# QKV's opening: the condition turned by TensorE, v's low parts on VectorE, products between turns

## The diff under test

The condition is loaded as two rows and turned by five transposes. b_ada's first two parts come in as a 65th row of the last slice of W_ada, against a row of ones in the silu. The two pairs of modulation rows are copied by VectorE and ScalarE, one pair each. The low parts of V's weights move from GpSimd to VectorE, between the chunk's splits. The first two hh are written by ScalarE straight from PSUM. The first four V products run slice by slice, in four PSUM tiles, between the turns of x. TensorE does transposes into a tile that nobody reads (idle) at several waits. Two of the QK weight stagings move to the tile xn, so that fewer loads wait. The preparation of the second chunk moves to later steps, and the later modulation starts two steps later, with W_ada's next columns asked for at p == 5 rather than at the next p == 0.

```diff
+    cT = sp[0][:, 0:2 * KT].rearrange("p (k b) -> p k b", b=2)
-    sq = wa0[2:5] + wa0[2:4]
+    sq = wa0[2:5] + [xf0[:, 0:2 * C], xf0[:, 2 * C:4 * C]]
+    def step(c, k):
+        if c:
+            return k
+        return k - 3 if 3 <= k < 6 else k - 2 if 7 <= k < 12 else -1
     def mod_step(c, f):
-        m = c * NF + f
-        return divmod(m, 10) if c <= HCH and m < 40 else (None, None)
+        m = c * NF + f - 2
+        return divmod(m, 10) if c <= HCH and 0 <= m < 40 else (None, None)
 # sync, modulation
+            if p == 5 and vi < 3:
+                e.wait_ge(s_am, vi + 1)
+                columns(vi + 1)
 # sync, begin
-            for b in range(2):
-                e.dma_start(cT[:, 0:4, b], cond[b, 0:512].rearrange("(k p) -> p k", p=128),
-                            allow_slow_non_contiguous=True).then_inc(s_cond, 16)
-            e.dma_start(cT[0:64, 4, :], cond[:, 512:576].rearrange("b p -> p b"),
-                        allow_slow_non_contiguous=True).then_inc(s_cond, 16)
+            e.dma_start(row[:, 0:C], cond[:, :]).then_inc(s_cond, 16)
...
+                    e.dma_start(wa0[4][64:65, :], b_ada[0:2 * C].rearrange("(o n) -> o n", o=1)).then_inc(s_wq[4], 16)
...
             for kt in range(KT):
-                if kt > 2:
-                    e.wait_ge(s_qlo, kt - 2)
-                elif kt == 2:
-                    e.wait_ge(s_vlo, KT - 1)
-                    load(1)
+                if kt == 3:
+                    e.wait_ge(s_tp, KT)
                 load_w(e, kt, QK, sq, s_wq)
+            e.wait_ge(s_vlo, KT - 1)
+            load(1)
+            e.wait_ge(s_qlo, 3)
+            columns(0)
 # tensor
+        def first_products():
+            pairs = [passes_t(wh, wl, wm, wr, hh[0], lo[0], slice(2 * C + u % 2 * HALF, 2 * C + (u % 2 + 1) * HALF),
+                              slice(u // 2 * 128, u // 2 * 128 + 128)) for u in range(4)]
+            for kt in range(KT):
+                if kt == 0:
+                    idle(8)
+                if kt < 3:
+                    prepare(0, 7 + kt)
+                if kt == 0:
+                    idle(4)
+                e.wait_ge(s_lo, kt + 1)
+                e.wait_ge(s_vhi, kt + 1)
+                e.wait_ge(s_vlo, kt + 1)
+                for u in range(4):
+                    for k in range(3 * kt, min(3 * kt + 3, 14)):
+                        w, a = pairs[u][k]
+                        ins = e.matmul(pm[u][:, 0:HALF], w, a, start=k == 0, stop=k == 13)
+                    if kt == KT - 1:
+                        ins.then_inc(s_mm, 1)
+        def idle(n):
+            for _ in range(n):
+                e.transpose(sp[1][:, 0:128], ident[:, :], ident[:, :])
 # tensor, first_modulation
+                if kt == 1:
+                    idle(12)
 # tensor, the start
-        e.wait_ge(s_sc, 4)
+        e.wait_ge(s_ident, 2)
+        idle(8)
+        e.wait_ge(s_cond, 16)
+        for kt in range(KT):
+            ins = e.transpose(cT[:, kt, :], row[:, kt * 128:kt * 128 + 128], ident[0:2, 0:2])
+        ins.then_inc(s_ct, 1)
+        idle(8)
+        e.wait_ge(s_sc, 5)
         first_modulation()
 # vector, first_modulation
-            for j in range(4):
-                r, o = 64 * (j // 2), (j % 2) * HALF
-                e.tensor_tensor(row0[r:r + 2, o:o + HALF], pm[j][r:r + 2, 0:HALF], bad0[r:r + 2, o:o + HALF],
-                                ALU.add).then_inc(s_row0, 1)
...
+            for j in range(2):
+                e.tensor_copy(row0[0:2, j * HALF:(j + 1) * HALF], pm[j][0:2, 0:HALF]).then_inc(s_row0, 1)
+            e.tensor_copy(row0[0:2, C:640], pm[1][0:2, HALF - 64:HALF]).then_inc(s_row0, 1)
 # vector
-        for n in range(5, 13):
-            prepare(0, n)
+        for kt in range(KT):
+            low(e, kt, V, sv, s_vhi, s_vlo)
+            prepare(0, 5 + kt)
+        low(e, 0, QK, sq, s_qhi, s_qlo)
...
-                    if c == 0:
-                        for kt in range(n, n + 1 if n < 3 else KT):
+                    if c == 0 and n:
+                        for kt in range(n if n == 1 else n + 1, n + 2):
                             low(e, kt, QK, sq, s_qhi, s_qlo)
 # scalar
+                if k < 2:
+                    e.activation(hh[0][:, kt, :], pt[j][:, :], ACT.Identity, bias=adaT[:, 0, kt, b:b + 1],
+                                 scale=adaT[:, 1, kt, b:b + 1]).then_inc(s_hh, 1)
...
+        first_modulation()
         for kt in range(KT):
             high(e, kt, V, sv, s_wv, s_vhi)
-        for n in range(5, 13):
-            prepare(0, n)
+            prepare(0, 5 + kt)
 # gpsimd
-        for kt in range(KT):
-            low(e, kt, V, sv, s_vhi, s_vlo)
```

More of the change, by code:

```diff
@@ L404, in phase_qkv @@
     xin = [A.sb(f"x{i}", [128, 4, C]) for i in range(2)]
-    cT = A.sb("cT", [128, KT, 2])
     ex = A.sb("ex", [128, KT, 2])
@@ L408, in phase_qkv @@
     rc = A.sb("rc", [128, KT, 2])
-    bad0 = A.sb("bad0", [66, C])
     row0 = A.sb("row0", [66, 640])
@@ L430, in phase_qkv @@
     s_x, s_wq, s_wv = A.sems("x", 2), A.sems("wq", KT), A.sems("wv", KT)
-    s_cond, s_bad0, s_ident, s_cz = A.sem("cond"), A.sem("bad0"), A.sem("ident"), A.sem("cz")
-    s_sc, s_am0, s_row0 = A.sem("sc"), A.sem("am0"), A.sem("row0")
+    s_cond, s_ident, s_cz = A.sem("cond"), A.sem("ident"), A.sem("cz")
+    s_ct, s_sc, s_am0, s_row0 = A.sem("ct"), A.sem("sc"), A.sem("am0"), A.sem("row0")
     s_vhi, s_vlo, s_qhi, s_qlo = A.sem("vhi"), A.sem("vlo"), A.sem("qhi"), A.sem("qlo")
@@ L447, in phase_qkv @@
     sv = [xin[1][:, t, :] for t in range(4)] + [tf2[:, :, :].rearrange("p i t -> p (i t)")[:, 0:C]]
-    sq = wa0[2:5] + wa0[2:4]
+    xf0 = xn[:, :, :].rearrange("p t c -> p (t c)")
+    sq = wa0[2:5] + [xf0[:, 0:2 * C], xf0[:, 2 * C:4 * C]]
     V, QK = slice(2 * C, 3 * C), slice(0, 2 * C)
@@ L459, in high @@
     def high(e, kt, cols, stg, s_w, s_hi):
-        e.wait_ge(s_w[kt], (16 if cols is QK else 0) + (16 if kt < 4 else 32))
+        e.wait_ge(s_w[kt], (2 if cols is QK else 1) * (16 if kt < 4 else 32))
         e.activation(wh[:, kt, cols] if kt < 4 else wm[:, cols], stg[kt], ACT.Copy).then_inc(s_hi, 1)
@@ L511, in load, with columns @@
                 s_x[c % 2], 16)
+        def columns(vi):
+            cs = slice(VS[vi] * C, (VS[vi] + 1) * C)
+            e.dma_start(wa[:, 0:4, :], W_ada[0:512, cs].rearrange("(k p) c -> p k c", p=128)).then_inc(s_wa, 16)
+            e.dma_start(wa[0:64, 4, :], W_ada[512:576, cs]).then_inc(s_wa, 16)
         def row_free(vi):
@@ L520, in modulation @@
             v = VS[vi]
[L521 to L528, removed]
+            if p == 5 and vi < 3:
+                e.wait_ge(s_am, vi + 1)
+                columns(vi + 1)
+            elif p == 0:
                 row_free(vi)
@@ L548, in begin @@
                     load(0)
-            for v in range(2):
-                e.dma_start(bad0[64 * v:64 * v + 2, :], b_ada[v * C:(v + 1) * C].partition_broadcast(2)).then_inc(s_bad0, 16)
+                elif kt == 3:
+                    e.dma_start(wa0[4][64:65, :], b_ada[0:2 * C].rearrange("(o n) -> o n", o=1)).then_inc(s_wq[4], 16)
             for kt in range(KT):
@@ L625, in sync @@
             e.wait_ge(s_wv[i], 16 if i < 4 else 32)
-            e.wait_ge(s_wq[i], 32 if i < 4 else 48)
-        e.wait_ge(s_cond, 48)
-        e.wait_ge(s_bad0, 32)
+            e.wait_ge(s_wq[i], 32 if i < 4 else 64)
+        e.wait_ge(s_cond, 16)
         e.wait_ge(s_bv, 32)
@@ L695, in product @@
             for k, (w, a) in enumerate(pairs):
[L696 to L700, removed]
+                if n == 8 and k % 3 == 0:
                     e.wait_ge(s_qhi, k // 3 + 1)
@@ L704, in product @@
             ins.then_inc(s_mm, 1)
+        def first_products():
[20 more added lines that the diff above has]
+                e.transpose(sp[1][:, 0:128], ident[:, :], ident[:, :])
         def first_modulation():
             for kt in range(KT):
-                n = 128 if kt < 4 else 64
-                e.wait_ge(s_wq[kt], 16)
+                if kt == 1:
+                    idle(12)
+                n = 128 if kt < 4 else 65
+                e.wait_ge(s_wq[kt], 16 if kt < 4 else 32)
                 for j in (0, 2, 1, 3):
@@ L728, in tensor @@
         turn_modulation()
-        for n in range(7, 13):
-            prepare(0, n)
         for c in range(NCH):
@@ L741, in tensor @@
                     max_rows()
-                if kind == "qk":
+                if (c, kind, n) == (0, "v", 0):
+                    first_products()
+                elif (c, kind, n) == (0, "v", 1):
+                    pass
+                elif kind == "qk":
                     product(c, 8 + n, passes(wh, wl, wm, wr, h, l, slice(n * 128, n * 128 + 128), slice(0, CH)),
@@ L750, in tensor @@
                 if c + 1 < NCH:
-                    prepare(c + 1, k)
+                    prepare(c + 1, step(c, k))
     def vector(e):
@@ L782, in prepare @@
                     e.wait_ge(s_mm, UN * (c - 1))
```

(25 more changed lines are left out.)

## The computation

```python
ada = silu(c) @ W_ada + b_ada
shift_msa, scale_msa, gate_msa, shift_mlp, scale_mlp, gate_mlp = split(ada, 6)
h = layernorm(x) * (1 + scale_msa) + shift_msa
x = x + gate_msa * attention(h, W_qkv, b_qkv, W_proj, b_proj)
h = layernorm(x) * (1 + scale_mlp) + shift_mlp
x = x + gate_mlp * (gelu(h @ W_fc1 + b_fc1) @ W_fc2 + b_fc2)
```

## Baseline

| what | us |
|---|---|
| median time | 3432.73 (3432.28 to 3433.08) |
| profiled execution, its own time | 3432.41 |
| its span | 3430.7 |
| TensorE (PE) busy | 3404.5 (99%) |
| VectorE (DVE) busy | 1980.5 (58%) |
| ScalarE (ACT) busy | 1487.3 (43%) |
| TensorE busy in 0 to 10, 10 to 20, 20 to 30 | 2.08, 7.39, 5.93 |
| granted clock in 20 to 30, 30 to 40, 50 to 60 | 0.59, 0.90, 0.87 |
| V matmuls, start to start, at the full clock | 0.13 |
| one cast on VectorE, 128x512; one subtraction | 0.41; 0.69 |
| rounding (ScalarE) and low part (VectorE) of QK weights, 128x1152 | 1.15; 1.35 |

### Its profile

One profiled execution on the slowest core, in us unless ns is written; L12 is line 12 of the kernel. 1 busy time (PEld: TensorE's weight loads), 2 busy tenths in 40 slices (PEclk: granted clock), 3 DMA queues, 4 the chain that ended last, 5 costly groups with the idle time before them and its releaser, 6 DMA issues. The chain is left out here.

```text
span 3430.7 us, 46549 instructions
## 1 busy us (share of the span) xinstructions
PE 3404.5 (99%) x16991; PEld 2279.7 (66%) x16991; DVE 1980.5 (58%) x3591; ACT 1487.3 (43%) x2788; POOL 368.9 (11%) x289
## 2 busy tenths in 40 slices
PE   8999999999999999999999999999999999999999
PEld 6888855454454554544545545447989989898988
DVE  5446567677676676776766767754643333433332
ACT  3223255566555555555555555566531111211110
POOL 1000010111100000001000000005710101000000
PEclk9999999999999999999999999999999999999999
DMA  6554431211212111121211112114851212321211
GB/s 211 176 168 143 136 95 30 61 45 42 56 31 55 30 48 37 30 56 33 51 33 40 45 30 55 31 34 143 276 173 51 80 48 92 124 85 45 77 53 53
DMA packets 133110, 265.89 MB, mean 78 GB/s; under 512 B 18628, under 2 KB 39876, under 8 KB 125972
## 3 DMA queue, kind: packets, MB, share of 16 engines
q1 hardware_dynamic: 132888, 262.91, 25.4%
HBM read 164.51 MB, written 97.26 MB: 76 GB/s over the span
## 5 line engine op out<-in xcount | busy, mean ns | idle before, releaser
L1213 DVE TENSOR_REDUCE q_mx<-b_sp 128x1 f32<-128x512 f32 x1968 | 1196.3, 675 | 228.5 <-PE b_sp L1151 228.5
L1270 ACT ACTIVATE b_pt<-b_st 128x512 f32<-128x512 f32 x2009 | 1013.6, 626 | 441.6 <-PE b_st L1168 434.3
L1181 PE MATMUL b_op<-b_pt,b_vs 128*37 128x512 f32 x4096 | 929.4, 596 | 0.0
L1181 PEld LDWEIGHTS b_op<-b_pt,b_vs 128*37 128x37 f32 x4096 | 223.7, 113 | 567.3 <-issue 440.8
L2064 ACT ACTIVATE d_af<-n_pf,q_mx 128x512 f32<-128x512 f32 x140 | 96.2, 688 | 697.8 <-PE n_pf L1963 697.1
L1981 PE MATMUL d_pm<-d_vh,d_ah 128*128 128x288 f32 x1152 | 339.3, 295 | 0.4 <-DVE d_al L2016 0.4
L1982 PE MATMUL d_pm<-d_vl,d_ah 128*128 128x288 f32 x1152 | 339.4, 295 | 0.0
L1983 PE MATMUL d_pm<-d_vh,d_al 128*128 128x288 f32 x1152 | 339.3, 295 | 0.0
L1336 POOL TENSOR_TENSOR w_oc<-b_oa,b_ob 37x512 f32<-37x512 f32 x127 | 163.1, 1284 | 1589.8 <-DVE b_ob L1246 1583.8
L1151 PE MATMUL b_sp<-q_hh,q_lo 108*128 108x512 f32 x688 | 284.1, 413 | 0.9 <-PEq L955 0.9
L1168 PE MATMUL b_st<-q_qs,q_ks 110*128 110x512 f32 x697 | 275.7, 397 | 0.0
(11 more groups left out here) (346 smaller groups left out, 4757.5 us busy)
## 6 DMA issues: line engine op xcount, KB each, us to landing
qkh<-a_th SPq DMA_DIRECT2D x72, 256.0 KB, 2.0
qkl<-a_tl SPq DMA_DIRECT2D x72, 256.0 KB, 2.1
d_yi<-y SPq DMA_DIRECT2D x64, 288.0 KB, 3.0
n_oi<-hw SPq DMA_DIRECT2D x12, 1024.0 KB, 5.7
vd<-a_vx SPq DMA_DIRECT2D x8, 1184.0 KB, 6.2
b_vs<-vd SPq DMA_DIRECT2D x32, 296.0 KB, 2.8
a_x<-in_x SPq DMA_DIRECT2D x8, 1152.0 KB, 6.2
ot<-w_oc SPq DMA_DIRECT2D x128, 72.0 KB
```

What stands on the lines that cost most here:

```text
L1181: ins = e.matmul(op[64 * a:64 * a + VW, :], vs[h % 2][:, 2 * j + a, :], pt[g % NP][:, a * 512:a * 512 + 512], start=j == 0, stop=j == 7)
L1213: e.tensor_reduce(mx[:, k // 4, k % 4:k % 4 + 1], sp[slot % 4][:, :], AX.X, ALU.max).then_inc(s_mx, 1)
L1270: e.activation(pt[g % NP][:, a * 512:a * 512 + 512], bank(x)[:, :], ACT.Exp, scale=SCALE).then_inc(s_p, 1)
```

## On the chip

About level: a run takes 0.37% less time than it did.

The changed kernel takes 3420.49 us (median of 6 runs, 3419.55 to 3421.19) where the kernel before takes 3433.07 (6 runs): 12.6 us less. The ratio is 0.9963, with a 95% interval of 0.995 to 0.9976. Its profiled execution took 3421.19 us.

What follows compares the result with a forecast made beforehand. TensorE, busy 99% of the span, was taken to bound the kernel. Gains of 7 + 1.9 + 1.5 + 1.5, or 11.9 us, less about 1, gave 3422 us, 8 times in 10 within 3417.5 and 3426.5.

Steps and rivals of the forecast that it cites:

- the head start of the loads: Opening: loads 1.3 us earlier, so the modulation ends at 16 us instead of 17.3.
- the modulation rows, shared by two engines: Opening: row copies shared by VectorE and ScalarE, with the rows at 17.1 us instead of 19.6.
- VectorE sets the pace of the first products: First V products: VectorE needs about 1.8 us for each of five turns, ending near 27.6 us.
- four products fill the turns: First chunk: TensorE does twelve instructions (1.6 us) per turn; four V products nearly done by 28.7 us, before about 36.7.
- VectorE's first low part of QK's weights delays the eviction by 0.8 us: After the first four V products: VectorE's first low part of QK delays their eviction by 0.8 us.
- the first term, 7 us: Opening up to the first QK product: QK starts near 37 us instead of 44.13, 7 us won.
- the reason given for the lost wait: First QK products: waits of 1.53 and 0.33 us should go because the QK weights are asked for sooner.
- the waits and the slow clock: First QK products: 1.9 us of waits go, and with them 1.5 us of slow clock over eight products.
- the wait for modulation weights, 1.5 us: Later modulation: the one wait for its weights, 1.5 us, goes as their load moves up.
- One us was taken off for semaphores and unread turns: Whole forecast: about 1 us is taken off the 11.9 us sum for semaphores and unread turns.
- The strongest way to the other side: First products and QK: ScalarE-VectorE chain lags, slow clock stays, nearly all given back, 3433.5 us; no chance of its own stated.

## Looking back

### Why the prediction was right, and where a step was not

The main cause of the 12.6 us is that TensorE, which is busy 99% of the run, does the first chunk's products earlier, without holes and at the full clock: the first QK product starts at 36.12 us instead of 44.13, the two QK products from there take 6.53 us instead of 10.38, and one later wait of 1.5 us is gone. Nearly all of that is still there when attention starts, 13.2 us earlier. Of the 11.9 us in the opening, some 2.3 (the first 21 V instructions, 0.24 us apart before) and 1.6 (behind the wait in the first QK product) are slow clock. It is gone in the changed kernel, and with no unread turns too. The prediction said 3422 us; 3420.49 were measured.

- That the head start of the loads moves everything: the forecast put the loads 1.3 us earlier and the modulation's end at 16. The first big load is issued at 1.44 instead of 2.79 us, and the modulation's last products end at about 15.5. With the condition loaded as single elements again, the last slice of W_ada was multiplied 2.4 us later and attention started 2.4 us later. This term was under-sized.
- That the modulation rows, shared by two engines, are turned at 17.1: they are at 16.54, 1.0 us behind the modulation's end as forecast, instead of 2.3. No run put back the copies alone.
- **A step that failed** is that VectorE sets the pace of the first products, at about 1.8 us for each of five turns, ending near 27.6. VectorE's slices come 1.7 us apart (its low parts start at 21.43, 23.16, 24.90) and its last split ends at 26.7, but TensorE is the one that is full: it has no wait from 19.85 to 28.2 us, a turn and twelve instructions take it 2.02 us, and it comes to the last slice at 27.16. The result was near by luck, as the two engines need about as long: four V products were to be nearly done by 28.7, and their last instruction starts at 28.09. What was forecast right is that four products fill the turns: with the products one after the other behind the turns, QK started at 40.16, so doing four at once is worth 4.0 us.
- That VectorE's first low part of QK's weights delays the eviction by 0.8 us: TensorE waits 0.22 there. With the points above this made the first term, 7 us, come out at 8.0.
- **The other step that failed** is the reason given for the lost wait: "as the QK weights are asked for sooner". In the kernel before, the slice that TensorE waited for was loaded and rounded by 41.64 us; VectorE took its low part at 46.43, behind 3 us of the second chunk's normalisation. With QK's weights staged and loaded as before, but the second chunk's preparation still at its later steps, QK started at 36.18 and no wait came back. With the old steps as well, TensorE waited 0.95 us ahead of the first QK product and 2.06 us in it, and attention started 4.8 us later. So the later steps suffice in the opening: the second chunk's statistics and normalisation no longer stand on VectorE ahead of the low parts of QK's weights. By the trace before, VectorE had no wait from 39.57 us until the last low part's end at 49.0, so sooner loads alone should not have helped; no run tried them alone. The size, 1.9 and 1.5 us for the waits and the slow clock, was near (3.85 measured).
- That the wait for modulation weights, 1.5 us, goes as their load moves up: it is gone from the waits. No run put back this load alone.
- One us was taken off for semaphores and unread turns. The unread turns cost nothing: without them attention starts 0.6 us later, and the median is 3421.07 us.
- The strongest way to the other side was a slow clock through the first products. The granted clock is 1.00 in every stretch from 20 to 60 us, and with no unread turns it is 1.00 there too.

The 1.5 us between forecast and result are the under-sized opening (13.2 us won at attention's start, where the sum less 1 gave 10.9) less what came back later, 0.6 us by the medians. Put back one by one, the parts move attention's start by 0.6 (unread turns), 4.0 (order), 4.8 (staging and steps together), 2.4 (condition) and 1.6 (GpSimd), 13.4 in all, without the wait of 1.5 and without the shared row copies. That is more than 13.2, so they overlap, and the split holds only for parts taken from the full change.

What stays open: in the output projection TensorE waited 0.4 us for the normalised x before and 3.3 us after, and 0.8 to 4.3 us in the six kernels with a part put back. In three of those six a wait of 1.7 to 2.0 us there was followed by the half clock, about 1.7 us more. Some medians also lie further from the changed kernel's than attention's start does: by 2.7 us with the V products behind the turns, by 3.2 with QK's weights staged as before, and by 3.3 with the old steps as well, where the clock stayed high in the profile. What brings these waits wasn't tested. In the changed kernel the longest of these waits stands behind a load of x that was issued 103.4 us into the phase instead of 100.7; it then took about as long (9.7 against 9.6 us). Whether the kernel before was lucky in its one profile or the change costs something there wasn't tested. Between these two profiles it is 2.0 us against the 13.2.

### What to carry to other kernels

When one engine is full from end to end, look for the time ahead of its first full stretch: of 13.2 us won ahead of attention, 12.6 were left at the end. Give the full engine several products to fill the turns of a slower one, so that each slice delivered is worth twelve instructions and not three. And when an engine waits for weights, look in the queue of the engine that prepares them for work of a later chunk that stands ahead, before moving the loads.

### What the runs showed of the hardware

- TensorE's clock: before, waits of 1.25 and 2.23 us with 0.53 us of work between them were followed by the low level (1.2 GHz of 2.4): the eight turns behind them took 1.94 us, where eight had taken 1.09, and the granted clock was 0.59 in 20 to 30 us. A single wait ahead of steady products ended either way. Without unread turns one of 1.96 us left the clock high in the opening. In the output projection waits of 1.72, 1.80 and 1.96 us were followed by the low level in three kernels (granted 0.83 in 2370 to 2380 us), and waits of 1.80 and 2.38 us in two others were not.
- The granted clock reads 1.00 in the first 10 us of the changed kernel, and yet its first sixteen unread turns run 8 in 1.97 us, where eight take 1.04 later. At the very start the pace of the instructions is to be read, not that column.
- GpSimd's work slows VectorE's: with GpSimd's low parts beside it, a subtraction of VectorE took 1.80 us instead of 0.69 and a cast up to 1.80 instead of 0.42. GpSimd's low part took 1.41 to 1.5 us where VectorE's takes 0.75. The Trainium skill, "GPSIMD Engine Reference", section "Specifications", says that GpSimd shares its SBUF interfaces with VectorE and that they contend when VectorE's instruction has two SBUF inputs or runs in a 2-port mode; by that rule the subtraction, which has two SBUF inputs, should slow, and the trace agrees (1.80 against 0.69). Which mode the cast runs in, the trace doesn't show.
- Three small loads of single elements ahead of the big ones moved the issue of the last of these by 1.6 us, and what waited for it by 2.4. The Trainium skill, "DMA: Bandwidth & Descriptors", section "Specifications", puts the smallest transfer for full rate at 512 bytes; no run here shows that figure, and the elements here have 4 bytes.
